# A gated cross-attention and top-1 MoE block: new order of work at the start of the expert loop, split gather semaphores, and matmuls on constants in TensorE's waits

### What is the reference?

```python
def attention(Q, K, V, mask, WQ, bQ, WK, bK, WV, bV, WO, bO):
    q, k, v = heads(Q @ WQ + bQ), heads(K @ WK + bK), heads(V @ WV + bV)
    scores = jnp.einsum('bhqd,bhkd->bhqk', q, k) / np.sqrt(16)
    scores = jnp.where(mask == 0, -jnp.inf, scores)
    attn = softmax(scores)
    return join_heads(attn @ v) @ WO + bO

def ffn(x, w_gate, b_gate, W1, b1, W2, b2):
    probs = softmax(x @ w_gate + b_gate)
    route_p, route_idx = probs.max(-1), probs.argmax(-1)
    h = relu(jnp.einsum('nd,edm->enm', x, W1) + b1[:, None, :])
    y = jnp.einsum('enm,emd->end', h, W2) + b2[:, None, :]
    return y[route_idx, arange(n)] * route_p[:, None]

x = x + tanh(g_xattn) * attention(layernorm(x), ctx, ctx, mask, ...)
x = x + tanh(g_ffn) * ffn(layernorm(x), ...)
```

### What was edited?

Seven things change. (1) `keep_warm(n, of)` runs n matmuls on constants (or on zeros, at the start) into PSUM bank 0, whose results nobody reads: 30 of 512 columns before the first transpose, 10 of 384 in each of the last three steps of stage 1, 6 after it, 22 after the ranks, and 26 after the bias columns `b1`. (2) `h_full` moves into the memory of the query and output weights, and `picked` into that of the values, so ScalarE no longer waits for the table of gate probabilities. (3) In the step a = -1, slot 1's rows are turned between the two halves of slot 0's layer 1. (4) In the other steps ScalarE and VectorE do the copy and the low part of the turned rows between the two halves of ReLU and its split. (5) The gathers use four semaphores instead of one, and a gather waits for the one four before it. (6) In the routing the expert is found from logits in another scaling, with fewer VectorE operations on the way to `onehot`; the exponentials' sum and reciprocal, and the last low part of W2, move behind the index lists. (7) The loops of stage 3 on ScalarE and VectorE are written out instead of looping in hardware.

```diff
 POOL_CUTS = 4
+AHEAD = 4
...
         v_blk = sb("v_blk", [P, B, PAIRS, PVW])
-        wq_sb = sb("wq_sb", [P, DC, D])
-        wo_sb = sb("wo_sb", [P, DC, D])
+        w_qo = sb("w_qo", [P, 2, DC, D])
+        wq_sb, wo_sb = w_qo[:, 0, :, :], w_qo[:, 1, :, :]
...
         r_a, r_b, cmp_k = (tail[:, n * P:(n + 1) * P].rearrange("p (t e) -> p t e", e=E) for n in range(3))
+        cmp_e = cmp_k
...
         pick_b = work_b[:, :].bitcast(F16).rearrange("p (t n) -> p t n", t=TILES)
-        picked = early[:, :].bitcast(F16)[:, 0:TILES * 4 * SLOTS].rearrange(
+        picked = v_blk[:, :, :, :].rearrange("p b j n -> p (b j n)").bitcast(F16)[:, 0:TILES * 4 * SLOTS].rearrange(
...
         b1_slots = tail[:, 0:FC * SLOTS].rearrange("p (f a) -> p f a", f=FC)
-        h_full = work_b
+        h_full = w_qo[:, :, :, :].rearrange("p i c d -> p (i c d)")
...
         x1_stats = sem("x1_stats")
+        warm_zeroed = sem("warm_zeroed")
...
         gate_p_ready = sem("gate_p_ready")
-        gathered = sem("gathered")
+        gathered = [sem(f"gathered{n}") for n in range(AHEAD)]
...
+        warm = w_part(CHUNKS - 4, 0, 3)[:, 0:512]
+        ps_warm = bank(0)
...
-        FULL3 = (1, 1 + (SLOTS - 4) // 2 * 2)
         def slot(a):
-            return not isinstance(a, int) or 0 <= a < SLOTS
-        def pipeline3(eng, step, before=None):
-            for a in range(-3, FULL3[0]):
+            return 0 <= a < SLOTS
+        def pipeline3(step, before=None):
+            for a in range(-3, SLOTS):
...
                     before(a)
-                step(a, a % 2)
-            with eng.Fori(FULL3[0], FULL3[1] - 1, 2) as a:
-                for n in range(2):
-                    step(a + n, (FULL3[0] + n) % 2)
-            for a in range(FULL3[1], SLOTS):
...
             def gather(g):
-                wait_past(pool, gathered, 16 * g)
+                wait_past(pool, gathered[g % AHEAD], g // AHEAD * 16)
...
                                         bass.IndirectOffsetOnAxis(ap=idx_in[:, g:g + 1], axis=0)
-                                        ).then_inc(gathered, 16)
-            AHEAD = 4
+                                        ).then_inc(gathered[g % AHEAD], 16)
...
                         act.wait_ge(b1_ready, 1)
-                        act.wait_ge(ptable_made, 1)
-                    for h in range(2):
-                        act.wait_ge(h_made, (a + 1) * 2 + h + 1)
-                        wait_past(act, h_lo_made, a * 2 + h + 1)
-                        for f in range(h * FC // 2, (h + 1) * FC // 2):
-                            cols = slice(f * P, (f + 1) * P)
-                            ins = nc.scalar.activation(h_full[:, cols], ps_h[1 - odd][:, cols], ACT.Relu,
-                                                       bias=b1_slots[:, f, bass.ds(a + 1, 1)])
-                        ins.then_inc(h_made_full, 1)
+                def hidden(h):
+                    act.wait_ge(h_made, (a + 1) * 2 + h + 1)
+                    wait_past(act, h_lo_made, a * 2 + h + 1)
+                    for f in range(h * FC // 2, (h + 1) * FC // 2):
+                        cols = slice(f * P, (f + 1) * P)
+                        ins = nc.scalar.activation(h_full[:, cols], ps_h[1 - odd][:, cols], ACT.Relu,
+                                                   bias=b1_slots[:, f, bass.ds(a + 1, 1)])
+                    ins.then_inc(h_made_full, 1)
+                x_first = a == -1
+                if slot(a + 1) and not x_first:
+                    hidden(0)
...
                                          ACT.Copy).then_inc(xt_hi_ready, 1)
+                if slot(a + 1):
+                    if x_first:
+                        hidden(0)
+                    hidden(1)
...
-            pipeline3(act, step3)
+            pipeline3(step3)
...
+            nc.vector.memset(warm, 0.0).then_inc(warm_zeroed, 1)
...
+            def split_w2_low(t, odd):
+                dve.wait_ge(w2_hi_made, t + 1)
+                nc.vector.scalar_tensor_tensor(w_part(t, odd, 3), w_raw(t, odd, 1), WSC,
+                                               w_part(t, odd, 2), ALU.mult, ALU.subtract).then_inc(w2_lo_made, 1)
...
                                             ALU.subtract).then_inc(shift_made, 1)
-                if tile(i - 2):
-                    dve.wait_ge(w2_hi_made, i - 1)
-                    nc.vector.scalar_tensor_tensor(w_part(i - 2, odd, 3), w_raw(i - 2, odd, 1), WSC,
-                                                   w_part(i - 2, odd, 2), ALU.mult, ALU.subtract
-                                                   ).then_inc(w2_lo_made, 1)
+                if tile(i - 2) and not (isinstance(i, int) and i == TILES + 1):
+                    split_w2_low(i - 2, odd)
...
             dve.wait_ge(gate_loaded, 48)
-            dve.wait_ge(std2_ready, 1)
-            link(route, nc.vector.reciprocal(r_t[:, :], r_t[:, :]))
-            dve.wait_ge(logits_made, TILES)
...
-            link(route, nc.vector.tensor_tensor(r_a[:, :, :], ps_logits, by_tile(r_t[:, :]), ALU.mult))
-            link(route, nc.vector.tensor_tensor(r_a[:, :, :], r_a[:, :, :], by_expert(bg_sb[:, :]), ALU.add))
+            nc.vector.tensor_copy(cmp_e[:, :, E - 1], c32_sb[:, C_EM8 + E - 1:C_EM8 + E].to_broadcast([P, TILES])
+                                  ).then_inc(route, 1)
+            steps[route] += 1
+            dve.wait_ge(std2_ready, 1)
+            link(route, nc.vector.tensor_tensor(r_b[:, :, :], by_tile(r_t[:, :]), by_expert(bg_sb[:, :]), ALU.mult))
+            dve.wait_ge(logits_made, TILES)
+            link(route, nc.vector.tensor_tensor(r_a[:, :, :], ps_logits, r_b[:, :, :], ALU.add))
             link(route, nc.vector.tensor_reduce(r_u[:, :], r_a[:, :, :], AX.X, ALU.max))
-            nc.vector.tensor_tensor(r_b[:, :, :], r_a[:, :, :], by_tile(r_u[:, :]), ALU.subtract
-                                    ).then_inc(lshift_ready, 1)
-            link(route, nc.vector.tensor_tensor(r_a[:, :, :], r_a[:, :, :], by_tile(r_u[:, :]), ALU.is_equal))
-            link(route, nc.vector.tensor_tensor(r_a[:, :, :], r_a[:, :, :],
-                                                by_expert(c32_sb[:, C_EM8:C_EM8 + E]), ALU.mult))
-            link(route, nc.vector.tensor_reduce(r_u[:, :], r_a[:, :, :], AX.X, ALU.min))
-            link(route, nc.vector.tensor_scalar(r_u[:, :], r_u[:, :], -1.0, None, ALU.min))
+            link(route, nc.vector.tensor_tensor(r_b[:, :, :], r_a[:, :, :], by_tile(r_u[:, :]), ALU.subtract))
+            link(route, nc.vector.scalar_tensor_tensor(cmp_e[:, :, 0:E - 1], r_b[:, :, 0:E - 1], 0.0,
+                                                       c32_sb[:, C_EM8:C_EM8 + E - 1].unsqueeze(1).to_broadcast(
+                                                           [P, TILES, E - 1]), ALU.is_equal, ALU.mult))
+            link(route, nc.vector.tensor_reduce(r_u[:, :], cmp_e[:, :, :], AX.X, ALU.min))
...
-            dve.wait_ge(lexp_ready, 1)
-            link(route, nc.vector.tensor_reduce(r_t[:, :], r_b[:, :, :], AX.X, ALU.add))
-            link(route, nc.vector.reciprocal(prob[:, :], r_t[:, :]))
+            link(route, nc.vector.reciprocal(r_t[:, :], r_t[:, :]))
+            nc.vector.tensor_tensor(r_b[:, :, :], r_b[:, :, :], by_tile(r_t[:, :]), ALU.mult
+                                    ).then_inc(lshift_ready, 1)
...
                                     ).then_inc(idx_ready, 1)
+            split_w2_low(TILES - 1, (TILES - 1) % 2)
...
+            dve.wait_ge(lexp_ready, 1)
+            link(route, nc.vector.tensor_reduce(r_u[:, :], r_b[:, :, :], AX.X, ALU.add))
+            link(route, nc.vector.reciprocal(prob[:, :], r_u[:, :]))
...
-                    dve.wait_ge(gathered, (a + 4) * 16)
+                    dve.wait_ge(gathered[(a + 3) % AHEAD], ((a + 3) // AHEAD + 1) * 16)
...
                     slot_stats()
-                if slot(a + 1):
+                if slot(a + 1) and a != -1:
                     low_of_hidden(0)
-                    low_of_hidden(1)
...
                                             ).then_inc(xt_lo_ready, 1)
+                if slot(a + 1):
+                    if a == -1:
+                        low_of_hidden(0)
+                    low_of_hidden(1)
...
-            pipeline3(dve, step3, before3)
+            pipeline3(step3, before3)
...
+            def keep_warm(n, of):
+                for _ in range(n):
+                    pe.matmul(ps_warm[:, 0:of.shape[1]], of[:, 0:P], of, start=True, stop=True)
+            pe.wait_ge(warm_zeroed, 1)
+            keep_warm(30, warm)
...
                     pe.wait_ge(wo_loaded, 16)
+                if i >= TILES - 1:
+                    pe.wait_ge(shift_made, TILES)
+                    keep_warm(10, c16_sb[:, :])
...
+            keep_warm(6, c16_sb[:, :])
...
             mm.then_inc(rank_made, 1)
+            keep_warm(22, c16_sb[:, :])
...
             mm.then_inc(b1_made, 1)
+            keep_warm(26, c16_sb[:, :])
...
```

(19 more changed lines are left out.)

### What does the profiler show before the change?

The page is one execution under the profiler, slowest core; times in us unless marked ns, Lnnn a source line. Parts: engine busy times, 40 slices in busy tenths (PEclk is TensorE's granted clock), DMA queues, the critical chain, the costliest instruction groups (busy, mean ns, idle before and its releaser), DMA issues.

```text
span 327.0 us, 8487 instructions
## 1 busy us (share of the span) xinstructions
PE 280.4 (86%) x2618; PEld 238.8 (73%) x2618; DVE 227.9 (70%) x534; ACT 189.5 (58%) x444; POOL 135.1 (41%) x152
## 2 busy tenths in 40 slices
PE   1896998999999999987216599999999999999991
PEld 1554687888887778876216498988889889889880
DVE  2974677888888888876774667677676676776630
ACT  3114888888888888897401454554645645545420
POOL 2294206666876656575113122332423424323121
PEclk9857999999999999987556899999999999999998
DMA  6952344444445354510001001020111110111000
GB/s 171 321 183 90 127 139 138 146 158 148 144 144 175 129 201 159 169 50 32 3 16 40 26 23 46 23 64 24 51 44 34 41 51 27 37 47 50 14 2 0
DMA packets 20059, 28.52 MB, mean 87 GB/s; under 512 B 2605, under 2 KB 16559, under 8 KB 20032
## 3 DMA queue, kind: packets, MB, share of 16 engines
q1 hardware_dynamic: 17072, 22.49, 21.2%
q0 software_dynamic: 2272, 5.12, 5.4%
q10 hardware_dynamic: 688, 0.53, 0.5%
HBM read 23.93 MB, written 5.11 MB: 89 GB/s over the span
## 4 chain that ended last, share of the span: by engine, by line
PE 78%; DVE 8%; ACT 4%; DMA 3%; issue 3%; SPq 1%; POOL 0%; DVEq 0%; ACTq 0%
PE ps L1216 8%; PE ps L1060 7%; PE ps L1115 7%; PE ps L1219 7%; PE ps L1217 7%; PE ps L1244 6%; PE ps L1246 6%; PE ps L1245 6%; PE ps L1091 5%; PE ps L1099 4%; PE ps L1085 4%; DMA weights_even<-bias_rows 2%; PE ps L1127 2%; PE ps L1226 2%; PE ps L1107 2%
## 5 line engine op out<-in xcount | busy, mean ns | idle before, releaser
L694 ACT ACTIVATE work_b<-ps,stage 128x128 f32<-128x128 f32 x184 | 52.3, 368 | 32.9 <-PE ps L1219 28.8
L563 POOL DMA_INDIRECT out<-weights_even,idx_out x23 | 23.3, 1014 | 91.2 <-DVE weights_even L1009 91.2
L1216 PE MATMUL ps<-xt_pair,weights_even 128*128 128x128 f16 x184 | 41.5, 226 | 7.9 <-DVE xt_pair L989 5.2
L969 DVE CAST work_a<-work_b 128x512 f16<-128x512 f32 x46 | 19.7, 428 | 35.2 <-ACT work_b L694 33.9
L1219 PE MATMUL ps<-xt_pair,weights_even 128*128 128x128 f16 x184 | 41.3, 225 | 0.0
L1219 PE MATMUL ps<-xt_pair,weights_odd 128*128 128x128 f16 x184 | 41.3, 224 | 0.0
L1217 PE MATMUL ps<-xt_pair,weights_odd 128*128 128x128 f16 x184 | 41.3, 224 | 0.0
L1217 PE MATMUL ps<-xt_pair,weights_even 128*128 128x128 f16 x184 | 41.3, 224 | 0.0
L1216 PE MATMUL ps<-xt_pair,weights_odd 128*128 128x128 f16 x184 | 41.2, 224 | 0.0
L551 POOL DMA_INDIRECT stage<-x_rows,idx_in x23 | 24.4, 1060 | 25.6 <-DVE idx_out L942 11.3
L1060 PE MATMUL ps<-stage,q_t 128*128 (+1 forms) x64 | 32.4, 630 | 2.4 <-ACT q_t L648 2.4
(11 more groups left out here) (178 smaller groups left out, 795.7 us busy)
## 6 DMA issues: line engine op xcount, KB each, us to landing
weights_odd<-w SPq DMA_DIRECT2D x16, 512.0 KB, 3.9
weights_even<-w SPq DMA_DIRECT2D x16, 512.0 KB, 3.9
stage<-x SPq DMA_DIRECT2D x4, 512.0 KB, 7.7
x_rows<-x_now SPq DMA_DIRECT2D x16, 128.0 KB, 1.7
stage<-x_rows,idx_in POOLq DMA_INDIRECT x23, 3.0
out<-weights_even,idx_out POOLq DMA_INDIRECT x23
work_a<-ctx ACTq DMA_DIRECT2D x1, 256.0 KB, 2.6
work_c<-wk ACTq DMA_DIRECT2D x1, 256.0 KB, 6.4
```

What stands on the lines that cost most here:

```text
L694: ins = nc.scalar.activation(h_full[:, cols], ps_h[1 - odd][:, cols], ACT.Relu, bias=b1_slots[:, f, bass.ds(a + 1, 1)])
L1216: pe.matmul(o, w_hi, x_hi[:, c, :], start=(c == 0), stop=False)
```

### How long did it take before?

| | before |
|---|---|
| median of 3 runs | 326.32 us (321.79 to 331.71) |
| the profiled execution, its own time | 328.83 us |
| its span | 327.0 us |
| TensorE busy in the span | 280.4 us (86%) |
| VectorE busy | 227.9 us (70%) |
| ScalarE busy | 189.5 us (58%) |
| mean granted TensorE clock | 0.924 |
| TensorE's share of the chain that ended last | 78% |
| TensorE's waits: index lists / first turn of stage 3 | 5.5 us in all / 3.3 us |

### Faster or slower?

Faster: a run takes 3.3% less time than it did.

| | before | after |
|---|---|---|
| median | 326.32 us (321.79 to 331.71) | 314.40 us (313.10 to 314.98) |
| ratio | | 0.967 [0.959, 0.976] |
| profiled execution / its span | 328.83 / 327.0 us | 314.98 / 313.2 us |
| mean granted TensorE clock | 0.924 | 0.978 |

The account below looks back on a forecast made before the run. The prediction took TensorE to bound both long stages, leaving gains at the start, routing and expert-loop entry: 5 + 2 + 7 = 14 us, so 326.3 becomes about 312.5 us, range 306 to 319.5.

Parts of the forecast that it names:

- The steady steps keep their length: Steady expert steps: no change in length, since TensorE is busy 19.59 of 20 us.
- The start gains 5 us: Start, up to the first scores: 30 leading matmuls raise the clock early, keys about 1 us later, net gain 5 us.
- 10 us at the low clock: Start: about 10 us of TensorE work on the chain runs at the low clock.
- Tail and routing: 2 us gained: End of stage 1 and routing, up to slot 0's layer 1: that layer starts only some 2 us earlier.
- the first three terms: Tail and routing: last projections gain about 4 us, constants overrunning short waits lose 2, shorter VectorE chain gains 1.
- slower case: Clock fails across waits, constants at half speed: start gains nothing, 12 us lost before first turn, about 333 us; chance 0.03.
- The entry gains 7 us: Slot 0's layer 1 to its layer 2: from 13.9 to about 6.5 us, layer 1 of slots 0 and 1 back to back.
- The sum: Whole kernel: 5 at the start, 2 in tail and routing, 7 at the entry, together 14 us gained.

### Why was the prediction right in its sum and wrong in its terms?

The main cause of the gain is the changed expert loop, not the matmuls on constants. Its new order of work shortened the steady steps and the way from slot 0's layer 1 to its layer 2 (the entry), and its loops on ScalarE and VectorE are written out. Without any matmul on constants the changed kernel took 315.9 us beside 331.4 for the kernel before on the same chip, while the constants alone on the kernel before brought it only from 330.3 to 324.2 us. The whole change took 314.6 beside the same 330.3. Of the 13.8 us between the two traces, 6.1 lie in the steady steps and 5.6 in the entry.

- **"The steady steps keep their length": wrong, and the largest miss.** The forecast read them as bound by TensorE, since it was busy 19.59 of 20 us. They fell from 5.92/6.00 to 5.64 us, which is 6.1 us from slot 0's layer 2 to the end. Before, each layer 1 began 0.27 us after VectorE had made the low part of the turned rows, which stood behind both halves of the hidden rows on ScalarE and VectorE. The step was a ring: layer 1, ReLU, split, turned rows, next layer 1. Now the turned rows go between the halves and their low part is ready 1.4 us early. With the old order put back in the steady steps alone, a step took 5.83 us and the kernel 319.2 us, 4.7 more on another chip, 4.0 of which lie in this stretch of the traces. Writing out the loops on ScalarE and VectorE alone shortened the step of the kernel before from 5.96 on average to 5.83 us, 2.4 us in its trace.
 The sign was in the profile: a matmul record of layer 2 lasts 0.27 us, while these matmuls start every 0.11 us, so the records overlap, and a gap of 0.3 us per step hardly shows as idle. The Trainium skill ("Perfetto Trace Analysis", Identifying the Most-Contended Engine) says that matmul busy time is a poor measure of how close TensorE is to its limit, and names the busy share of the weight loads among what to read instead. This trace agrees: weight loads were busy 17.73 of 20 us before and 18.97 after, where the matmuls' own busy time moved only from 19.59 to 20.00.
- **"The start gains 5 us": right in kind, too large.** It gained 3.0 us in the traces. The work between the keys and the first scores took 9.4 us instead of 14.6, 5.2 less, as forecast. But the 30 leading matmuls ran for 9.03 us and held up the context's transposes from 4.19 to 10.07 us, and the keys ended 2.2 us later (13.42 instead of 11.24), where the forecast had about 1 us. (Its own terms, 10 us at the low clock and this delay, give a gain of 4 us, not 5.) The low clock at the start was also taken as fixed. In a run without constants it stayed at 1.00 and the first scores came at 19.8 us, earlier than with them (22.9).
- **"Tail and routing: 2 us gained": wrong in sign.** It came out 1.0 us longer. The forecast's own terms add up to 1 us gained, not 2 (4 and 1 gained, 2 and 2 lost). The tail of stage 1 and the way to the index lists gave 3.5 us, near the 3 of the first three terms, but the constants gave at most 1 us of it: from the first scores to `onehot` took 133.6 us before, 132.5 with the constants alone, 130.5 with the whole change and 130.8 with all of it but the constants. Some 0.8 us is the shorter VectorE chain (1.7 us instead of 2.5 from the last logits to `onehot`), and where the rest comes from stays open. Slot 0's layer 1 then came 4.5 us later behind the index lists. About 1.0 of that is the work moved there on VectorE, forecast as 2. The rest comes of the 26 matmuls on constants, put at 4 us, which took 7.17: TensorE had run nothing but a few small matmuls in the 6.1 us before them, the clock had fallen (0.51 in 165 to 170 us), and most of them ran at half speed, past the moment when the rows were ready (167.34 us) by 3.9 us. Without them the kernel took 312.9 us, 1.6 less by the medians, which are from different chips, and 1.1 less by the traces of these stretches. The forecast put the failure of the clock across such waits into its slower case only.
- **"The entry gains 7 us": right in kind, somewhat too large.** It went from 13.8 to 8.1 us. With the wait for the table and the old order in that step put back, and the constants kept, it took 11.9 us, 3.8 more: TensorE idled 4.1 us ahead of slot 1's layer 1, and the clock fell, so that this layer 1 took 4.0 us instead of 2.7. With the new order and no constants it took 10.2 us, 3.6 less than before. The constants without the new order left it at 13.1 us: TensorE idled 4.1 us there too, and the clock was at 0.50 when slot 1's layer 1 ran. So most of this gain is the order, which shortens the wait, and the full gain came only where the new order met a high clock in slot 0's layer 1.
- **The sum** was 14 us and the traces show 13.8, because the missed 6 us of the steady steps made up for 2 at the start, 3 in the routing and 1.4 at the entry. By the steps alone, with the steady part left at zero, the kernel would have gained 7.7 us. That the time came out so close is luck.

Open is how much the constants bring beside the rest. The medians with and without them differ by 1.5 us at most, on different chips, and the runs without them spread over 12.5 us. The trace without constants is 17.9 us shorter than that of the kernel before: 6.1 of this lie at the start, where its clock happened to stay up, 6.3 in the steady steps, 3.6 in the entry and 2.8 on the way to `onehot`, and 1.0 is lost behind the index lists. So about 12 us are there without constants or a better start, 10 of them in the expert loop. What the gathers' four semaphores and the new routing bring by themselves no run shows.

### What carries over to other kernels?

When an engine seems full, look at the boundary between two steps before calling it the bound: if its first instruction always starts a fixed short time after another engine's last product, the step is a ring through those engines, and moving the product that closes the ring ahead of work that is not urgent shortens every step. Size matmuls on constants by their price at the low clock, and compare what they hold up with what they give. Here the 26 ahead of the first turn were to take 4 us, took 7.17 and cost more than they gave. The 30 at the start also ran past the moment when the context was there, by 5.9 us, and still gained 3 us beside a start at the low clock, and lost 3 beside one at the high clock. Shortening the wait itself needs no such matmuls: in the run without any, slot 1's layer 1 followed slot 0's after 0.7 us and the clock stayed at 1.00 (175 to 180 us), where in the old order TensorE waited 4.1 us and the clock fell.

### What did the runs show of the hardware?

- The runs with constants lie closer together: 325.5 to 337.9 us for the kernel before on one chip and 310.9 to 323.4 without constants, but 313.1 to 315.0 with them on the first chip, and six of seven runs within 2.6 us on another. On the kernel before, too, the constants alone gave 322.9 to 325.7 us beside 325.6 to 334.5. Part of this lies at the start: in the six traces with constants the first scores come at 22.4 to 23.5 us, in the three without at 19.8, 25.9 and 26.9.
- At the very start the record of the granted clock says 1.00, but the first dozen of the leading 512-column matmuls start 0.43 us apart, and the rest 0.21. These are the paces of the 1.2 and the 2.4 GHz level. The Trainium skill ("TensorE: Matmul & The Clock Gate", Part 1: The HAM clock gate) says that the throttled state is the default and activity releases it. This pace agrees, the record of the clock at that place does not.
- A hardware loop on ScalarE and VectorE cost 0.09 to 0.17 us per step where these engines closed the ring, though both were busy for less than three quarters of the span. Written out, the steps also have fixed addresses in place of ones from a register, and the two were not separated.
